# Graph attention with base tiles: their loads and stores issued by ScalarE, and VectorE's comparisons placed between the first four additions

## The edit

Base tiles: SyncE's queue no longer stores them and fetches the next ones. ScalarE issues both, right after it has copied a base tile to SBUF: first the fetch, then, when its copy is complete, the store. The first loads, before the loop, stay with SyncE.

Comparisons, in the four attentions of full width: the whole MT of a group becomes two comparisons of half the size, with the semaphore counted twice per group. Where VectorE had made both halves of M and MT ahead of the additions, the first half of M now stands ahead of the first addition, the second half ahead of the second, and the two halves of MT ahead of the third and the fourth. The narrow attention keeps its order.

```diff
--- before.py
+++ after.py
@@ -923,6 +923,7 @@
     mid = (G - helped) // 2
     narrow_ = F < D
     MB = 2 if narrow_ else 4
+    PARTS = 1 if narrow_ else 2
     sem = lambda n: c.sem(name + n)
     s_stage, s_M, s_MT, s_er, s_z, s_w = sem("stage"), sem("M"), sem("MT"), sem("er"), sem("z"), sem("w")
     s_row, s_const = [sem("row0"), sem("row1")], sem("const")
@@ -955,7 +956,7 @@
             def _(sp):
                 def load_row(g, b):
                     if not below(g, 2):
-                        sp.wait_ge(s_MT, g - 1)
+                        sp.wait_ge(s_MT, (g - 1) * PARTS)
                     sp.dma_start(row[:, b].rearrange("p k e -> p (k e)"),
                                  edges.locals[at(g * G, G), :].rearrange("k e -> (k e)").partition_broadcast(P)).then_inc(s_row[b], 16)
                 for g in range(2):
@@ -1037,7 +1038,7 @@
                             pe.wait_ge(s_z, g)
                     elif not below(g, 2):
                         pe.wait_ge(s_z, g - 1)
-                    pe.wait_ge(s_MT, g + 1)
+                    pe.wait_ge(s_MT, (g + 1) * PARTS)
                     for k in range(G):
                         mm = pe.matmul(ps_e[b][:, k, :], MT[:, b, k, :],
                                        er[:, at(ids[k]), 0:2 * heads].rearrange("p a h -> p (a h)"), start=True, stop=True)
@@ -1079,8 +1080,8 @@
                 if not one:
                     st(v.memset(ring[:, :, :, F + heads:F + heads + 1], 1.0))
 
-                def hots(g, m):
-                    for half in range(2):
+                def hots(g, m, halves=range(2)):
+                    for half in halves:
                         cols = edges.dst_cols[:, at(g * G + 4 * half, 4)].unsqueeze(2).to_broadcast([P, 4, P])
                         v.tensor_tensor(M[:, m, 4 * half:4 * half + 4, :], numbers.unsqueeze(1).to_broadcast([P, 4, P]), cols,
                                         ALU.is_equal).then_inc(s_M, 1)
@@ -1102,15 +1103,18 @@
                     a = acc[:, at(tid), 0:nr].rearrange("p a f -> p (a f)")
                     v.tensor_tensor(a, a, ps_o[k][:, 0:nr], ALU.add).then_inc(s_add, 1)
 
-                def places(b, loaded):
-                    v.wait_ge(s_row[b], loaded * 16)
-                    v.tensor_tensor(MT[:, b].rearrange("p k e -> p (k e)"), row[:, b].rearrange("p k e -> p (k e)"),
-                                    own_number.to_broadcast([P, G * P]), ALU.is_equal).then_inc(s_MT, 1)
+                def places(b, rb, loaded, parts=range(PARTS)):
+                    v.wait_ge(s_row[rb], loaded * 16)
+                    for part in parts:
+                        n = G // PARTS
+                        ks = slice(n * part, n * part + n)
+                        v.tensor_tensor(MT[:, b, ks].rearrange("p k e -> p (k e)"), row[:, rb, ks].rearrange("p k e -> p (k e)"),
+                                        own_number.to_broadcast([P, n * P]), ALU.is_equal).then_inc(s_MT, 1)
                 v.wait_ge(s_const, 2)
                 for g in range(2):
                     if g < MB // 2:
                         hots(g, g)
-                    places(g, 1)
+                    places(g, g, 1)
 
                 def turn(i):
                     for r in range(R):
@@ -1125,10 +1129,14 @@
                         st(v.scalar_tensor_tensor(zb, zb, 0.2, zb, ALU.mult, ALU.max))
                         st.wait()
                         v.tensor_tensor(zb, zb, ps_e[b][:, :, heads:2 * heads], ALU.subtract).then_inc(s_z, 1)
-                        if not narrow_:
-                            hots(g + 2, (r + 2) % MB)
-                        places(r % 2, i * (R // 2) + r // 2 + 2)
+                        loaded = i * (R // 2) + r // 2 + 2
+                        if narrow_:
+                            places(r % 2, r % 2, loaded)
                         for k in range(G):
+                            if k < 2 and not narrow_:
+                                hots(g + 2, (r + 2) % MB, [k])
+                            elif k in (2, 3) and not narrow_:
+                                places(r % 2, r % 2, loaded, [k - 2])
                             if not (first(i) and r == 0):
                                 add(g - 1, k, ids[k])
                         if side:
@@ -1858,14 +1866,7 @@
 
     def store(self, sp, i, r):
 
-        j, real = self.tile(i, r)
-        if r % 2 == 0 or not real:
-            return
-        b = r // 2
-        sp.wait_ge(self.s_out, j + 1)
-        sp.dma_start(self.out[at(j * P, P), :], self.stage[:, b]).then_inc(self.s_store[b], 16)
-        if not (isinstance(j, int) and j + 2 >= T):
-            self.fetch(sp, j + 2, b)
+        pass
 
     def stored(self, sp):
         for b in range(2):
@@ -1905,6 +1906,10 @@
         if not (isinstance(i, int) and i == 0):
             act.wait_ge(self.s_store[b], i * 16)
         act.copy(self.stage[:, b], self.ps[:, 0:D]).then_inc(self.s_out, 1)
+        if not (isinstance(j, int) and j + 2 >= T):
+            self.fetch(act, j + 2, b)
+        act.wait_ge(self.s_out, j + 1)
+        act.dma_start(self.out[at(j * P, P), :], self.stage[:, b]).then_inc(self.s_store[b], 16)
 
 
 class ExpertsTwo:
```

## What the kernel has to compute

```
feat = (h @ W.T).reshape(n, heads, F)
e    = leaky_relu(el[src] + er[dst], 0.2)          # per edge and head
ex   = exp(e - shift[dst])
out  = segment_sum(feat[src] * ex, dst) / segment_sum(ex, dst)
```

```
h1  = relu(h0 + norm * (inputs @ wb0.T + bb0))
out = h2 + norm * (concat([inputs, h1]) @ wb1.T + bb1)
```

## Baseline

| | us |
|---|---|
| median of three runs | 7609.42 (7582.68 to 7612.81) |
| the profiled execution's own time | 7594.15 |
| its span in the profile | 7592.1 |

### Its profile

One profiled execution on the slowest core, in us unless ns is written; L12 is line 12 of the kernel. 1 busy time (PEld: TensorE's weight loads), 2 busy tenths in 40 slices (PEclk: granted clock), 3 DMA queues, 4 the chain that ended last, 5 costly groups with the idle time before them and its releaser, 6 DMA issues. The chain is left out here.

```text
span 7592.1 us, 112683 instructions
## 1 busy us (share of the span) xinstructions
PE 5498.8 (72%) x24830; PEld 4388.4 (58%) x24831; DVE 4562.4 (60%) x10376; ACT 2365.4 (31%) x7955; POOL 4317.8 (57%) x4558
## 2 busy tenths in 40 slices
PE   3677777577777734991788887677777379999993
PEld 2555555455555533661666665566666367777773
DVE  4667767745555573755577777466666545555547
ACT  3333333232222211331444444322222122323220
POOL 0666666166666612003477776377777067777772
PEclk9788777678787856995867777777777589999995
DMA  4444444354444412221454444344444032222257
GB/s 164 127 130 130 128 126 133 107 160 133 138 137 136 140 56 79 69 68 48 122 133 133 133 132 114 108 132 132 132 132 128 8 78 52 57 52 57 52 55 182
DMA packets 477042, 821.88 MB, mean 108 GB/s; under 512 B 101198, under 2 KB 290501, under 8 KB 475376
## 3 DMA queue, kind: packets, MB, share of 16 engines
q0 software_dynamic: 200032, 468.97, 25.9%
q1 hardware_dynamic: 262304, 336.91, 13.9%
q10 hardware_dynamic: 14592, 14.68, 0.6%
HBM read 711.47 MB, written 109.96 MB: 108 GB/s over the span
## 5 line engine op out<-in xcount | busy, mean ns | idle before, releaser
L984 POOL DMA_INDIRECT g_ring<-table,g_idx x3328 | 3149.2, 946 | 1268.9 <-issue 966.3
L1070 PE MATMUL g_po<-g_ring,g_M 128*128 128x257 f32 (+3 forms) x8832 | 2654.8, 458 | 1026.6 <-DVE acc L1103 438.4
L1070 PEld LDWEIGHTS g_po<-g_ring,g_M 128*128 128x128 f32 x8832 | 1898.6, 243 | 1628.7 <-DVE acc L1103 611.8
L1103 DVE TENSOR_TENSOR acc<-acc,g_po 128x257 f32 (+2 forms) x3328 | 1414.5, 425 | 710.7 <-DVE acc L1103 408.9
L984 POOL DMA_INDIRECT g_ring<-tab_s,g_idx x1088 | 1027.5, 944 | 351.9 <-issue 323.6
L1042 PEld LDWEIGHTS g_pe<-er,g_MT 128*128 128x128 f32 x6720 | 905.4, 211 | 135.4 <-issue 102.3
L1107 DVE TENSOR_TENSOR g_MT<-g_row,g_pc 128x1024 f32<-128x1024 bf16 x562 | 682.2, 1214 | 441.3 <-DMA g_row<-e1locals 438.0
L1042 PE MATMUL g_pe<-er,g_MT 128*128 x6720 | 870.1, 265 | 70.2 <-DVE g_MT L1107 46.2
L1020 ACT ACTIVATE g_ring<-g_ring 128x32 f32<-128x32 f32 (+1 forms) x3328 | 772.9, 321 | 6.8
L992 ACT COPY g_idx<-e1src_cols 128x8 int32 (+1 forms) x428 | 84.0, 197 | 1756.9 <-PE g_po L1070 1693.5
L1085 DVE TENSOR_TENSOR g_M<-g_pc,e1dst_cols 128x512 f32<-128x512 f32 x848 | 545.8, 685 | 5.3 <-ACT g_pc L996 5.3
(11 more groups left out here) (373 smaller groups left out, 4797.2 us busy)
## 6 DMA issues: line engine op xcount, KB each, us to landing
g_row<-e1locals SPq DMA_DIRECT2D x424, 256.0 KB, 4.1
g_ring<-table,g_idx POOLq DMA_INDIRECT x3328, 2.8
g_row<-e2locals SPq DMA_DIRECT2D x138, 256.0 KB
y_dram<-v_ys SPq DMA_DIRECT2D x64, 384.0 KB
g_ring<-tab_s,g_idx POOLq DMA_INDIRECT x1088, 2.4
m_y<-y_dram ACTq DMA_DIRECT2D x16, 896.0 KB, 11.3
s_hT<-turned_x SPq DMA_DIRECT2D x98, 128.0 KB, 2.9
m_y<-y_dram SPq DMA_DIRECT2D x12, 896.0 KB, 11.1
```

The source lines that it names most:

```text
L984: pool.indirect_dma_start(out=ring[:, r, k, 0:width], out_offset=None, in_=table, in_offset=bass.IndirectOffsetOnAxis(ap=idx[:, r, k:k + 1 ...
L1070: pe.matmul(ps_o[k][:, 0:nr], M[:, r % MB, k, :], ring[:, r, k, 0:nr], start=True, stop=True).then_inc(s_main, 1)
L1103: v.tensor_tensor(a, a, ps_o[k][:, 0:nr], ALU.add).then_inc(s_add, 1)
```

## Forecast, written ahead of the run

GpSimd's gathers were taken to bound the wide attentions at about 10.0 us a group. Savings of 145 less 15 us in the first attention and 115 in the second gave 7609 - 245 = 7364 us, range 7330 to 7430.

## Timing with the edit

New time over old: 0.9671, so faster.

| | before | after |
|---|---|---|
| median, us | 7611.11 (7582.68 to 7618.74, 4 runs) | 7356.34 (7346.66 to 7363.99, 4 runs) |
| ratio | | 0.9671 (95% interval 0.9644 to 0.9699) |
| span of the profiled execution, us | 7592.1 | 7344.9 |

What follows compares the result with a forecast made beforehand.

Steps and rivals of the forecast that it cites:

- Its mechanism: Attentions with base tiles: SyncE holds the next row load behind its wait for ScalarE's copy; VectorE waits 129.2 and 226.1 us.
- The floor: Four wide attentions: GpSimd's 8 gathers of 0.946 us, each after about 0.31 us of issue, take 10.05 us a group.
- The sum: Whole kernel: 145 us less 15 in the first attention, 115 in the second, nothing elsewhere; 7609 - 245 = 7364 us.
- 145 us in the first attention: First attention: 104 groups fall from 11.4 to 10.0 us each, before 15 us are taken off.
- the second term: Second attention: 104 groups fall from 11.1 to 10.0 us each, 115 us.
- The turn of 9.7 us: First attention: VectorE's turn without the row wait is 9.7 us, near 10.0, so 15 us are taken off.
- The comparisons: VectorE, wide attentions: comparisons between additions hide part of 1.0 us a turn and start the next matmuls about 2 us sooner.
- Splitting the comparison: VectorE, wide attentions: splitting the 1.216 us comparison in two costs some hundredths of a microsecond.
- The price on ScalarE: ScalarE, attentions with base tiles: two or three more issues per two groups fit, as it waits 4.2 us a group.

## Afterwards

### Why the prediction was right

The prediction was 7364 us with a range of 7330 to 7430; measured were 7356.34 us, 254.8 us less than before. Its mechanism held. That the number came within 8 us is in part luck, as the terms of its sum show below.

**The main cause.** What the kernel lost before the change came from one queue. SyncE loads the rows of local numbers from which VectorE makes its matrices, and it held the next load behind its wait for ScalarE's copy of a base tile, once in two groups in the two attentions that have base tiles. With only the base tiles' loads and stores moved to ScalarE, and VectorE's comparisons left where they were, the kernel took 7351.45 us, which can't be told from the whole change; VectorE's wait for rows went from 438.0 us to 5.8. With rows and base tiles both issued by SyncE as before, but each base tile handled two groups later in its queue, it took 7355.91 us. So it was what stood behind the wait, and not which engine issued. The Trainium skill says the same of the second point (DMA: Bandwidth & Descriptors, "Issuing engines are not separate DMA queues"): issuing from several engines saves only the time that issuing takes. The two kernels agree with it, as they differ by 4.5 us, less than each one's own spread.

**The floor.** The forecast let the two attentions with base tiles fall to the rate of GpSimd's gathers (eight to a group of edges, 0.945 us each and 0.3 us of issue between them), 10.0 us a group, and no further. They came to 9.98 us, from 11.4 and 11.1, and the other three attentions stayed within 1.2 us of what they had taken. A ninth gather per group in the four wide attentions made the changed kernel 506.4 us slower in one run, 1.22 us a group of the 1.25 that it takes, so this floor is what sets the pace after the change.

**The sum.** It was (11.4 - 10.0) x 104 groups = 145 us in the first attention, less 15 because VectorE's turn (its work and waits for one group, without the wait for the row) of 9.7 us is near the floor there, so 130, and (11.1 - 10.0) x 104 = 115 us in the second. From first gather to last, the traces have 132.4 us for the first and 95.6 for the second. So the second term was 19 us too large, and the first came out by two errors that cancel. The turn of 9.7 us cost nothing: with the comparisons left ahead of the additions the first attention took 1038.8 us, no more than the third and fourth before the change (1039.7 and 1039.6). But both terms took the rate of one stretch for all 104 groups: over the whole attentions it had been 1170.9/104 = 11.26 and 1134.1/104 = 10.9 us a group, and VectorE had waited for a row only 50 times in each. The medians differ by 254.8 us and the profiled executions by 247.2, of which 16.3 lie outside the gathers; the sum had nothing for these, and no run shows what the 8.0 us of them between the first two attentions come from. So the total came out near the forecast though its parts were off by up to 19 us.

**The comparisons.** The forecast let their place hide part of the wait of one addition for the one before, 1.0 us a turn, and start the next matmuls 2 us sooner, and gave it no share of the sum. Beside the queue's part it has none (7356.34 with both, 7351.45 without the comparisons' part), though it does what was said in part: VectorE's idle time of one addition for another is 0.5 us a turn (39.1 us in 80 groups), and in the timelines of one turn of the second attention the first addition starts 0.6 us after the scores, against 2.3 us where the comparisons stand ahead and no row is late. Splitting the comparison was put at some hundredths of a microsecond; this term was too small: it costs 2 x 0.680 - 1.216 = 0.144 us a group, hidden under the gathers.

What the forecast didn't say is that alone, with the base tiles still stored and fetched by SyncE ahead of the rows, the comparisons' place brings the kernel to 7394.7 us, 86% of the whole gain by the medians (7614.75 - 7394.7 = 220 of 254.8). The late row then holds up six additions and not eight, TensorE goes on meanwhile, and in the second attention the wait of 3.3 us in two groups (133.8 us over 80 groups) vanishes under the gathers; only the first, where VectorE has more to do in a turn, stays at 10.5 us a group. I had expected 7460 us of it, as I subtracted the work that it takes from behind the row, and not what is left over the floor. So the change has two remedies for one loss, and their gains don't add up: 263 us and 220 us apart by the runs beside them (7614.75 before), 255 together.

**The price on ScalarE.** The forecast said that ScalarE has room for two or three issues in two groups. In the second attention there are three, and behind them its exponential was held in 23 of 40 pairs of groups of a stretch, 33.5 us in all and at most 1.6 each; with the base tiles issued by SyncE no such wait is in that stretch. In the first attention no such wait shows, and there ScalarE had been idle for 4.2 us a group before. Both stages run at 9.98 us a group all the same.

### What to carry to other kernels

A queue that waits for a result of one chain holds back every load behind it, also those for another chain that are due. Look in the timeline for issues that go out two at once right after a wait; move either the waiting transfer to the engine that makes the result, or put it behind the next loads in the same queue: both did the same here. Then find the floor, here 8 x 1.25 us of gathers, and count of each remedy only what stands above it: two remedies of the same loss don't add up. And take the loss from the whole stage, first gather to last, and not from a stretch of it: here the stretch made the two terms 13 and 19 us larger.

### What I had not expected of the hardware

Consecutive additions on VectorE, each of which waits for the one before, start 0.63 us apart (0.42 us, then 0.21 us of idle time). With a comparison between them, an addition is followed by the comparison after 0.33 us, less than its own duration of 0.41 us, and the comparison of 0.68 us by the next addition after 0.60:

```profile
1903.53 0.41 DVE L1104 TENSOR_TENSOR acc<-acc,g_po 128x257 f32 x1
1903.86 0.68 DVE L1086 TENSOR_TENSOR g_M<-g_pc,e1dst_cols 128x512 f32<-128x512 f32 x1
1904.46 0.41 DVE L1104 TENSOR_TENSOR acc<-acc,g_po 128x257 f32 x1
```

No row depends on the one right ahead of it, and each starts before that one's end; so a pair takes 0.93 us, where the comparison's 0.68 us and an addition's pitch of 0.63 us would be 1.31. The Trainium skill says of a chain of copies that a semaphore after each costs nothing extra (VectorE: DVE Perf Modes, "The DRAIN you can't avoid"). As far as that is meant of operations that also wait for the semaphore of the one before, this trace differs, and the measurement decides. VectorE's idle time between additions for each other was 69.8 us in 80 groups of the first attention with only the base tiles' issues moved, and 39.1 us in 80 with the comparisons between the additions too. No run took the semaphores away, so what an addition without its wait would take isn't shown. Here the gathers hid the difference.
